# Three early input loads of a graph and expert kernel, issued from ScalarE's queue in place of SyncE's

## Chip, cores and metric

The kernel runs as one program on the 8 cores of one Trainium2 chip. The metric is the device time of the slowest core in microseconds (us). The cores don't talk to each other: each computes its own 512 of the 4096 output rows and reads all of x and x2, and its own rows of adj, from device memory.

## What is computed

x and x2 are 4096x128, adj is 4096x4096. The reference, cut to what matters:

```
ax1 = adj @ layernorm(x);  ax2 = adj @ x2            # both scaled by (2 + eps)
h1, h2 = three layers relu(h @ W.T + b) of each      # 128 wide
x  = x + concat(h1, h2) @ Wm.T + bm
x  = x + shared_mlp(ln(x)) + top-2 of 4 expert MLPs  # gated by a softmax
```

Nearly two thirds of the time is the first line, two products of a 512x4096 block (a core's share of adj) with a 4096x128 matrix. The last two lines are called the tail here.

## The kernel before, in words

**Tiling.** The 4096 nodes are 8 groups of 512. Of each group g there is a tile of x, a tile of x2 (each 128 partitions x 4 x 128, 256 KB) and two chunks of adj. A chunk is two pieces of 128x512 (256 KB each). The four chunks of groups 0 and 1 are loaded piece by piece (`CUT = 4`), the later ones whole, 512 KB at a time. In this text a00 and a01 are the pieces of chunk 0, a10 and a11 of chunk 1 (group 0), a20 to a31 those of chunks 2 and 3 (group 1); x(g) and x2(g) are the tiles of group g.

**Splitting.** To reach float32 accuracy, every operand is split in a high part (rounded to fp32r) and a low part (the rest), and every product is three matmuls: high by high (line 768), high x or x2 tile by low order of it (771), low adj by high (774). ScalarE (ACT) makes the high parts: `split_x2` (line 375), `split_piece` (380), `split_chunk` (388), `split_z` of the normalised x (402). VectorE (DVE) makes the low parts: lines 494 (a piece), 500 (a chunk), 535 (x2), 540 (normalised x, `z_lo`). x is normalised first: DVE takes statistics of x(g) (525, then 509 and 511), GpSimd (POOL) turns them into `rstd` and `shift` (334 to 351), ACT applies them in four instructions (`normalise_x`, 395).

**Order of the work.** Each engine's order is written out by hand. ACT: x2(0), a00, normalise 0, a01, z_hi(0), a10, a11, x2(1), a20, a21, a30, a31, normalise 1, z_hi(1), x2(2), then group by group. DVE: statistics 0, x2(0), a00, a01, a10, statistics 1, a11, z_lo(0), x2(1), a20, a21, statistics 2, a30, a31, statistics 3, z_lo(1), x2(2), then group by group. TensorE (PE), for groups 0 and 1: 12 matmuls of x2 with the group's four pieces, then, once `z_lo_ready` has counted the group, 12 matmuls of x with the same pieces. From group 2 on x2 and x alternate chunk by chunk. Before its first piece PE runs 13 matmuls on an idle tile (line 779), and two after each piece of chunk 0.

**Loads.** All loads are issued by SyncE (SP), on one queue, in this order: x(0), x2(0), a00, a01, a10, a11, x(1), x2(1), a20, a21, x(2), a30, a31, x2(2), x(3), and so on. None of them waits for anything: every tile has a place of its own in SBUF. Each has its own semaphore (`x_landed[g]`, `x2_landed[g]`, `cut_landed[c]`, `adj_landed[c]`). ACT begins with a table load, which an activation of one column (`warm`, line 406) calls for.

Of the kernel before, what the change touches and what calls it, by code (L numbers as in the profile page):

```python
# [104 lines left out]
def gnn_moe_kernel(nc, adj, x, own_x, x2, weights, w_exp2_in, bias_cols, bias_bc, bias_rows, consts, out):  # L105
# [12 lines left out]
    with ExitStack() as ctx:  # L118
# [3 lines left out]
        def sem(name):  # L122
            return ctx.enter_context(nc.semaphore(name))


        def shared_home(name, raw_name, shape):

            sb(f"{name}_home", shape)
            offset = nc.sbuf_base - 4 * math.prod(shape[1:])
            return (nc.alloc_sbuf_tensor_at(raw_name, shape, F32, offset=offset),  # L130
                    nc.alloc_sbuf_tensor_at(name, shape, F32R, offset=offset))

        z_hi = sb("z_hi", [P, 2, NODES, P], F32R)
        z_raw, z_lo = shared_home("z_lo", "z_raw", [P, 2, NODES, P])
# [68 lines left out]
        x_landed = [sem(f"x_landed{g}") for g in range(XG)]  # L203
        x2_landed = [sem(f"x2_landed{g}") for g in range(XG)]
# [34 lines left out]
        x_rows = x.rearrange("(b p t) f -> b p (t f)", p=P, t=T)  # L239
        x2_rows = x2.rearrange("(b p t) f -> b p (t f)", p=P, t=T)  # L240
# [10 lines left out]
        def by_tile(ap):  # L251
            return ap.rearrange("p (t f) -> p t f", f=P)

        def x_rows_of(z, v, g):

            return z[:, v, T * g:T * (g + 1), :]
# [12 lines left out]
        @block.sync  # L269
        def _(sp):  # L270
            def load_x(g):
                sp.dma_start(x_rows_of(z_raw, 0, g), by_tile(x_rows[g])).then_inc(x_landed[g], 16)

            def load_x2(g):
                sp.dma_start(x_rows_of(z_raw, 1, g), by_tile(x2_rows[g])).then_inc(x2_landed[g], 16)

            def load_piece(c, k):
                sp.dma_start(adj_raw[:, c, k * ROWS:(k + 1) * ROWS],
                             adj[:, c * CCOLS + k * ROWS:c * CCOLS + (k + 1) * ROWS]
                             ).then_inc(cut_landed[c] if k == 0 else adj_landed[c], 16)  # L280

            def load_chunk(c):
                if c < CUT:
                    for k in range(CW):
                        load_piece(c, k)
                else:
                    sp.dma_start(adj_raw[:, c, :], adj[:, c * CCOLS:(c + 1) * CCOLS]).then_inc(adj_landed[c], 16)

            load_x(0)
            load_x2(0)  # L290
            load_chunk(0)
            load_chunk(1)
            load_x(1)
            load_x2(1)
            load_chunk(2)
            load_x(2)
            load_chunk(3)
            load_x2(2)
            load_x(3)
            for g in range(BY_BRANCH, XG):  # L300
                load_chunk(CPG * g)
                if g + 2 < XG:
                    load_x(g + 2)
                load_chunk(CPG * g + 1)
                if g + 1 < XG:
                    load_x2(g + 1)
            sp.dma_start(bbc[:], bias_bc.partition_broadcast(P)).then_inc(const_landed, 16)
            sp.dma_start(bcol[:], bias_cols).then_inc(const_landed, 16)
            sp.dma_start(brow[:], bias_rows).then_inc(const_landed, 16)
            sp.dma_start(cst[:], consts).then_inc(const_landed, 16)  # L310
            conv_cols, other_cols = slice(0, W_SHARED2 * P), slice(W_SHARED2 * P, W_COLS)
            sp.dma_start(w_plain[:, conv_cols], weights[:, conv_cols]).then_inc(conv_weights_landed, 16)
            sp.dma_start(w_plain[:, other_cols], weights[:, other_cols]).then_inc(weights_landed, 16)
            sp.dma_start(x_bias[:], own_x.rearrange("(p t) f -> p (t f)", t=T)).then_inc(own_x_landed, 16)
            sp.dma_start(w_exp2[:], w_exp2_in).then_inc(weights_landed, 16)
            out_rows = out.rearrange("(p t) f -> p t f", t=T)
            for part in halves:
                sp.wait_ge(out_ready[part.half], 1)
                sp.dma_start(out_rows[:, part.ts, :], by_tile(y[:, part.cols])).then_inc(stored, 16)
            sp.wait_ge(stored, 32)  # L320

        @block.gpsimd
        def _(pool):
# [41 lines left out]
            def half_inverse_std(part, _):  # L365
                plus_eps(0, part.ts, half_stats[part.half], half_var[part.half], 1)
                inverse_std(0, part.ts, half_var[part.half], half_rstd[part.half], 1)
# [4 lines left out]
        def _(act):  # L372
            def split_x2(g):
                act.wait_ge(x2_landed[g], 16)
                nc.scalar.activation(x_rows_of(z_hi, 1, g), x_rows_of(z_raw, 1, g), ACT.Copy).then_inc(x2_hi_ready, 1)  # L375
# [28 lines left out]

            act.wait_ge(warm_ready, 1)
            nc.scalar.activation(warm[:, 0:1], warm[:, 1:2], ACT.Exp)

            split_x2(0)
            split_piece(0, 0)
# [31 lines left out]
            def conv_input(part, _):  # L441
                act.wait_ge(dve_setup, 3)
                act.wait_ge(agg_done[0][part.half], 1)
                scaled_sum(part).then_inc(conv_in[0][part.half], 1)

            def partial(part, _):

                act.wait_ge(dve_setup, 3)
                act.wait_ge(agg_done[0][0], 1)
                scaled_sum(part).then_inc(partial_ready[0], 1)  # L450
# [39 lines left out]
        def _(dve):  # L490
# [125 lines left out]
            def partial(part, _):  # L616

                dve.wait_ge(agg_done[1][0], 1)
                scaled_sum(part).then_inc(partial_ready[1], 1)
# [9 lines left out]
            def merge(part, _):  # L629

                dve.wait_ge(merge_mm[part.half], 1)
                dve.wait_ge(x_bias_ready, 1)
                nc.vector.tensor_tensor(x1[:, part.cols], ps(MERGE_BANK, part), x_bias[:, part.cols], ALU.add
                                        ).then_inc(x1_ready[part.half], 1)
# [363 lines left out]
```

## Time and profile before

| | us |
|---|---|
| median of 2 runs (84.34 and 84.46) | 84.4 |
| the profiled execution, time | 84.32 |
| its span on the slowest core, core 2 | 82.5 |
| span of the other cores | 81.6 to 82.4 |
| PE, DVE, ACT, POOL busy in that span | 75.7, 55.4, 52.0, 27.7 |

The span goes from the first to the last instruction of a core; 1.8 us of the profiled execution's time lie around it. Times in rows are us from the start of the core's span. "SPq" is SyncE issuing a transfer. In the timeline a matmul's duration overlaps that of the next, so the pace is read from the starts. "Granted clock" 1.00 is TensorE at 2.4 GHz, 0.50 is 1.2 GHz. A transfer's time "to landing" counts from its issue to its last part.

### The profile page before, as it was taken

To read this page: it belongs to the slowest core of one execution; us is meant where nothing else is said; L and a number is where in the kernel's file an instruction comes from. 1 tells how busy PE (TensorE), PEld (TensorE's weight loads), DVE (VectorE), ACT (ScalarE), POOL (GpSimd) and SP (SyncE) were. 2 spreads that over 40 slices of the span, in tenths; PEclk is the share of its full clock that TensorE was granted. 3 is DMA by queue.
4 is the path that set the end of the run, shared out by engine and by line. 5 is a ranking of instruction groups with operands and counts; after the bars stand their busy time and mean duration, and the time that the engine had idled before them with its cause. 6 is when DMAs were issued, how large, how long until landed. Compare 5 with 4: busy or idle time off the path is not lost.

```text
span 82.5 us, 1220 instructions; the slowest of 8 cores (81.6 to 82.5 us)
## 1 busy us (share of the span) xinstructions
PE 75.7 (92%) x383; PEld 57.6 (70%) x383; DVE 55.4 (67%) x181; ACT 52.0 (63%) x103; POOL 27.7 (34%) x49
## 2 busy tenths in 40 slices
PE   4993689999899999999999999999999999999970
PEld 1330247687688888888888888999974795966760
DVE  1080359999998999999876978216376558556250
ACT  6030998499799999899899970043312439496400
POOL 5035002939997078493700000790004030000000
PEclk9999956999999999999999999999999999999999
DMA  0898999999999999999999971000000000000011
GB/s 12 265 186 154 310 319 302 348 355 220 365 308 345 334 343 268 372 329 283 305 298 284 341 303 70 8 4 0 0 0 0 0 0 0 0 8 0 4 64 64
DMA packets 6515, 14.79 MB, mean 179 GB/s; under 512 B 862, under 2 KB 1516, under 8 KB 6508
## 3 DMA queue, kind: packets, MB, share of 16 engines
q1 hardware_dynamic: 6508, 14.71, 57.8%
q8 instruction: 3, 0.05, 0.2%
q14 instruction: 4, 0.03, 0.1%
HBM read 14.44 MB, written 0.26 MB: 178 GB/s over the span
## 4 chain that ended last, share of the span: by engine, by line
PE 67%; DVE 14%; DMA 8%; ACT 5%; POOL 1%; SPq 1%; issue 1%
PE banks L768 15%; PE banks L771 14%; PE banks L774 14%; DMA adj_raw<-in_adj_dram 8%; PE banks L825 5%; DVE adj_lo L494 4%; PE banks L924 4%; DVE stats L525 3%; PE banks L891 3%; PE banks L839 2%; ACT adj_hi L380 2%; PE banks L854 2%; ACT z_raw L395 2%; PE banks L856 1%; DVE z_lo L540 1%; PE banks L855 1%
## 5 line engine op out<-in xcount | busy, mean ns | idle before, releaser
L768 PE MATMUL banks<-adj_hi,z_hi 128*128 128x512 f32 (+1 forms) x72 | 28.2, 392 | 2.7 <-ACT adj_hi L380 2.4
L771 PE MATMUL banks<-adj_hi,z_lo 128*128 128x512 f32 (+1 forms) x72 | 26.7, 371 | 0.0
L774 PE MATMUL banks<-adj_lo,z_hi 128*128 128x512 f32 (+1 forms) x72 | 26.7, 371 | 0.0
L768 PEld LDWEIGHTS banks<-adj_hi,z_hi 128*128 128x128 f32 x72 | 13.8, 192 | 7.3 <-issue 3.1
L435 ACT ACTIVATE work<-banks,bcol 128x256 f32<-128x256 f32 x22 | 9.7, 474 | 10.2 <-PE banks L825 6.5
L500 DVE TENSOR_TENSOR adj_lo<-adj_raw,adj_hi 128x1024 fp32r<-128x1024 f32 x12 | 14.6, 1221 | 1.6 <-ACT adj_hi L388 1.6
L774 PEld LDWEIGHTS banks<-adj_lo,z_hi 128*128 128x128 f32 x72 | 13.8, 191 | 2.8 <-DVE adj_lo L494 0.6
L771 PEld LDWEIGHTS banks<-adj_hi,z_lo 128*128 128x128 f32 x72 | 13.9, 193 | 2.2
L334 POOL TENSOR_TENSOR var<-mv,eps 128x4 f32<-128x4 f32 (+1 forms) x10 | 4.5, 448 | 27.5 <-DVE mv L511 27.5
L395 ACT ACTIVATE z_raw<-z_raw,shift,rstd 128x128 f32<-128x128 f32 x32 | 13.1, 480 | 0.5 <-POOL shift L351 0.5
L388 ACT ACTIVATE adj_hi<-adj_raw 128x1024 fp32r<-128x1024 f32 x12 | 12.4, 1049 | 0.7 <-DMA adj_raw<-in_adj_dram 0.7
L340 POOL TENSOR_TENSOR rstd<-var,mhalf 128x4 f32<-128x4 f32 (+1 forms) x10 | 10.8, 1079 | 0.2
L525 DVE BATCH_NORM_STATS2 stats<-z_raw 128x6 f32<-128x128 f32 x32 | 6.9, 275 | 2.9 <-DMA z_raw<-in_x_dram 2.9
L779 PE MATMUL banks<-idle 128*128 128x512 bf16 x17 | 7.4, 602 | 1.2 <-DVE idle L567 1.2
L494 DVE TENSOR_TENSOR adj_lo<-adj_raw,adj_hi 128x512 fp32r<-128x512 f32 x8 | 5.3, 679 | 4.6 <-ACT adj_hi L380 4.6
L825 PE MATMUL banks<-work,w_plain 128*128 128x256 f32 x28 | 7.8, 389 | 0.2
L380 ACT ACTIVATE adj_hi<-adj_raw 128x512 fp32r<-128x512 f32 x8 | 4.9, 625 | 4.4 <-DMA adj_raw<-in_adj_dram 4.3
L375 ACT ACTIVATE z_hi<-z_raw 128x512 fp32r<-128x512 f32 x8 | 5.0, 620 | 2.4 <-DMA z_raw<-in_x_dram 2.4
L540 DVE TENSOR_TENSOR z_lo<-z_raw,z_hi 128x512 fp32r<-128x512 f32 x8 | 5.4, 670 | 0.8 <-ACT z_hi L402 0.8
L825 PEld LDWEIGHTS banks<-work,w_plain 128*128 128x128 f32 x28 | 4.6, 190 | 1.4 <-ACT work L435 0.7
L535 DVE TENSOR_TENSOR z_lo<-z_raw,z_hi 128x512 fp32r<-128x512 f32 x8 | 5.5, 681 | 0.0
L346 POOL TENSOR_TENSOR neg_mean<-zero,mv 128x4 f32<-128x4 f32 x8 | 5.4, 681 | 0.0
(87 smaller groups left out, 86.5 us busy)
## 6 DMA issues: line engine op xcount, KB each, us to landing
adj_raw<-in_adj_dram SPq DMA_DIRECT2D x12, 512.0 KB, 15.0
z_raw<-in_x_dram SPq DMA_DIRECT2D x16, 256.0 KB, 10.1
adj_raw<-in_adj_dram SPq DMA_DIRECT2D x8, 256.0 KB, 7.9
w_plain<-in_weights_dram SPq DMA_DIRECT2D x1, 640.0 KB, 13.6
w_plain<-in_weights_dram SPq DMA_DIRECT2D x1, 512.0 KB, 15.1
x_bias<-in_own_x_dram SPq DMA_DIRECT2D x1, 256.0 KB, 14.9
out_dram<-y SPq DMA_DIRECT2D x2, 128.0 KB, 1.7
cst<-in_consts_dram SPq DMA_DIRECT2D x1, 201.0 KB
```

What stands on the lines that cost most here:

```text
L340: nc.gpsimd.tensor_tensor(rstd[:, slot, ts], var[:, slot, ts], mhalf[:, ts], ALU.pow).then_inc(rstd_sem, 1)
L388: nc.scalar.activation(adj_hi[:, c % HI_RING, :], adj_raw[:, c, :], ACT.Copy).then_inc(adj_hi_ready, 1)
L395: last = nc.scalar.activation(rows, rows, ACT.Identity, scale=rstd[:, g, t:t + 1], bias=shift[:, g, t:t + 1])
L435: return nc.scalar.activation(dst, src, ACT.Relu, bias=bcol[:, bias_col:bias_col + 1])
L494: nc.vector.tensor_tensor(adj_lo[:, c, cols], adj_raw[:, c, cols], adj_hi[:, c % HI_RING, cols].bitcast(F32), ALU.subtract).then_inc(adj_l ...
L500: nc.vector.tensor_tensor(adj_lo[:, c, :], adj_raw[:, c, :], adj_hi[:, c % HI_RING, :].bitcast(F32), ALU.subtract).then_inc(adj_lo_ready, 1)
L525: last = nc.vector.bn_stats(stats[:, g, t, :], z_raw[:, 0, T * g + t, :])
L768: nc.tensor.matmul(dst, zh, ah, start=start, stop=False)
L771: nc.tensor.matmul(dst, zl, ah, start=False, stop=False)
L774: return nc.tensor.matmul(dst, zh, al, start=False, stop=stop)
L779: nc.tensor.matmul(banks[:, 7, :], idle[:, 0:P], idle[:], start=True, stop=True)
L825: return nc.tensor.matmul(dst, wtile(w_plain, k), rhs, start=start, stop=stop)
```

## The change

SP no longer issues x(1), x2(1) and x(2). ACT issues these three, in this order, on its own queue, right after its table load and the one-column activation, ahead of `split_x2(0)`.

```diff
@@ SP
             load_x2(0)
             load_chunk(0)
             load_chunk(1)
-            load_x(1)
-            load_x2(1)
             load_chunk(2)
-            load_x(2)
             load_chunk(3)
             load_x2(2)
             load_x(3)
@@ ACT
             act.wait_ge(warm_ready, 1)
             nc.scalar.activation(warm[:, 0:1], warm[:, 1:2], ACT.Exp)
+            nc.scalar.dma_start(x_rows_of(z_raw, 0, 1), by_tile(x_rows[1])).then_inc(x_landed[1], 16)
+            nc.scalar.dma_start(x_rows_of(z_raw, 1, 1), by_tile(x2_rows[1])).then_inc(x2_landed[1], 16)
+            nc.scalar.dma_start(x_rows_of(z_raw, 0, 2), by_tile(x_rows[2])).then_inc(x_landed[2], 16)
 
             split_x2(0)
             split_piece(0, 0)
```

SyncE at the head of its program before (L272 loads an x tile, L275 an x2 tile, L278 a piece of adj, L287 a whole chunk):

```order
L272 DMA z_raw<-in_x_dram 128x512
L275 DMA z_raw<-in_x_dram 128x512
L278 DMA adj_raw<-in_adj_dram 128x512 x4
L272 DMA z_raw<-in_x_dram 128x512
L275 DMA z_raw<-in_x_dram 128x512
L278 DMA adj_raw<-in_adj_dram 128x512 x2
L272 DMA z_raw<-in_x_dram 128x512
L278 DMA adj_raw<-in_adj_dram 128x512 x2
L275 DMA z_raw<-in_x_dram 128x512
```

The same place of SyncE after the change:

```order
L272 DMA z_raw<-in_x_dram 128x512
L275 DMA z_raw<-in_x_dram 128x512
L278 DMA adj_raw<-in_adj_dram 128x512 x8
L275 DMA z_raw<-in_x_dram 128x512
L272 DMA z_raw<-in_x_dram 128x512
```

All eight pieces of adj now stand in a row; the three tiles that stood between them are gone from this queue.

ACT at the head of its program after the change (its lines are three lower than before, so L372 is line 375 of before, L377 is 380, L392 is 395, L399 is 402):

```order
L403 ACT_TABLE_LOAD
L403 ACTIVATE warm<-warm 128x1
L404 DMA z_raw<-in_x_dram 128x512
L405 DMA z_raw<-in_x_dram 128x512
L406 DMA z_raw<-in_x_dram 128x512
L372 ACTIVATE z_hi<-z_raw 128x512
L377 ACTIVATE adj_hi<-adj_raw 128x512
L392 ACTIVATE z_raw<-z_raw,shift,rstd 128x128 x4
L377 ACTIVATE adj_hi<-adj_raw 128x512
L399 ACTIVATE z_hi<-z_raw 128x512
L377 ACTIVATE adj_hi<-adj_raw 128x512 x2
```

The three transfers are new between the one-column activation and the first split; what follows stands as before. PE and DVE have the same instructions in the same order.

## Rows read from the trace of the kernel before

**Rows 1.** Spans and granted clock of the slowest core and of core 4.

```profile
core 2: 82.5 us, clock 0.977
...
core 4: 82.2 us, clock 1.000
```

**Rows 2.** Windows of core 2: length, busy time, granted clock, DMA share, GB/s.

```profile
1.50:3.40 1.90, 1.90 (x6) 0.66 (x5) 0.00 (x0) 0.72 (x2) 0.14 (x2) 1.00 0.69 180
...
5.00:8.00 3.00, 1.95 (x5) 0.44 (x3) 0.98 (x6) 0.23 (x1) 1.79 (x4) 1.00 0.90 140
8.00:12.00 4.00, 2.68 (x8) 1.39 (x8) 1.47 (x3) 3.85 (x9) 0.00 (x0) 0.81 1.00 311
12.00:15.00 3.00, 3.00 (x10) 1.72 (x8) 2.97 (x13) 2.28 (x4) 1.06 (x2) 0.68 0.97 291
...
30.00:55.00 25.00, 25.00 (x126) 21.34 (x125) 19.56 (x43) 18.75 (x34) 10.90 (x14) 1.00 0.78 250
```

**Rows 3.** Chain of waits of core 2 up to 22 us: start, us, what.

```profile
1.65 6.48 DMA adj_raw<-in_adj_dram
...
8.15 0.63 ACT adj_hi L380
8.78 1.54 ACT z_raw L395 x4
...
11.92 0.69 DVE adj_lo L494
...
20.54 0.58 DVE z_lo L540
...
21.17 0.50 PE banks L768
```

**Rows 4.** Timeline of ACT on core 2: start, us, what, idle time before it.

```profile
2.03 0.20 ACT L406 ACTIVATE warm<-warm 128x1 f32<-128x1 f32 x1
4.60 0.63 ACT L375 ACTIVATE z_hi<-z_raw 128x512 fp32r<-128x512 f32 x1 [2.37 <-DMA z_raw<-in_x_dram]
...
11.27 1.13 ACT L380 ACTIVATE adj_hi<-adj_raw 128x512 fp32r<-128x512 f32 x2
...
16.39 0.63 ACT L380 ACTIVATE adj_hi<-adj_raw 128x512 fp32r<-128x512 f32 x1 [0.16 <-DMA adj_raw<-in_adj_dram]
```

**Rows 5.** Transfers of core 2, issued at 2.12, 2.59, 3.06, 3.54, 4.01: us to landing.

```profile
adj_raw<-in_adj_dram SPq DMA_DIRECT2D x1, 256.0 KB, 6.7
...
adj_raw<-in_adj_dram SPq DMA_DIRECT2D x1, 256.0 KB, 7.4
...
adj_raw<-in_adj_dram SPq DMA_DIRECT2D x1, 256.0 KB, 7.5
...
z_raw<-in_x_dram SPq DMA_DIRECT2D x1, 256.0 KB, 8.1
...
z_raw<-in_x_dram SPq DMA_DIRECT2D x1, 256.0 KB, 8.3
```

**Rows 6.** Timeline of SyncE's queue on core 2: start, us, what.

```profile
0.74 0.38 SPq L272 DMA_DIRECT2D z_raw<-in_x_dram  x1
...
19.57 1.99 SPq L272 DMA_DIRECT2D z_raw<-in_x_dram  x1
```

**Rows 7.** Timeline of core 4, ACT, DVE and PE: the same steps as in rows 3.

```profile
6.26 0.63 ACT L380 ACTIVATE adj_hi<-adj_raw 128x512 fp32r<-128x512 f32 x1 [1.50 <-DMA adj_raw<-in_adj_dram]
...
9.64 1.28 ACT L380 ACTIVATE adj_hi<-adj_raw 128x512 fp32r<-128x512 f32 x2
...
12.11 0.63 ACT L375 ACTIVATE z_hi<-z_raw 128x512 fp32r<-128x512 f32 x1 [1.18 <-DMA z_raw<-in_x_dram]
...
20.30 0.50 PE L768 MATMUL banks<-adj_hi,z_hi 128*128 128x512 f32 x1 [0.94 <-DVE z_lo L540]
```

**Rows 8.** Transfers a01 and a10 of core 4, issued at 2.12 and 2.59: us to landing.

```profile
adj_raw<-in_adj_dram SPq DMA_DIRECT2D x1, 256.0 KB, 6.4
...
adj_raw<-in_adj_dram SPq DMA_DIRECT2D x1, 256.0 KB, 7.0
```

## The prediction

> **What bounds the kernel now.** I read the spans of the cores first, then the page's engine shares, then PE by windows, then the chain of waits up to the point from which PE never stops, and last the transfers that this chain begins with.
>
> The cores end within 0.9 us of one another, core 2 last at 82.5 and core 4 at 82.2 [rows 1]. PE is the bound of most of it: from 30 to 55 us it is busy 25.00 of 25.00 us at full clock [rows 2]. Its last stop before that is at 21.17 us, when it starts on the x matmuls of group 1 after a wait for z_lo(1) [rows 3]. On core 4 the same restart is at 20.30 us, after 0.94 us of idle time [rows 7]. I call it the restart. From it to the end of the span there are 82.5 - 21.17 = 61.3 us on core 2 and 82.2 - 20.30 = 61.9 us on core 4. The changed instructions all lie ahead of the restart, so the question is only by how much it moves.
>
> What sets the restart is the chain in rows 3. It begins with the transfer of a00, which lands at 8.13 us. ACT splits it at 8.15, normalises x(0) in four instructions, splits a01, makes z_hi(0) and splits a10 at 11.27 [rows 3, 4]: 3.12 us from a00 to a10, with no idle time between them. DVE takes a10 at 11.92 and then works through its list to z_lo(1) at 20.46 (the chain shows it at 20.54, after the one ahead has ended) without a stop: 8.54 us. PE follows 0.71 us later. So DVE's list, not the late transfers of a20 to a31, is what ends last; a31 was split on ACT at 16.39 [rows 4], and normalise, z_hi(1) take 2.3 us from there, so z_lo(1) could have started at about 19.3.
>
> The landings of core 2 follow from the chain (a00) and from issue and time to landing [rows 3, 5]: a00 8.1, a01 8.8, a10 10.0, a11 10.6, x(1) 11.6, x2(1) 12.3. Two others, x(0) and x2(0), are ahead of them, so these are the 3rd to the 8th transfer of 256 KB. The DMA engines are 0.90 busy at only 140 GB/s from 5 to 8 us, and 1.00 busy at 311 GB/s from 8 to 12 [rows 2]: no free share in either. The three moved tiles are needed late: ACT took x2(1) after a11, and DVE wants x(1) for statistics 1 behind a10, which it took at 11.92 [rows 3], when x(1) had landed. The one wait that an early tile would remove is ACT's 1.18 us for x2(1) on core 4 [rows 7], and that is off the chain, since DVE was behind.
>
> **The change part by part.**
>
> Removed from SP: three issues. They stood behind a11, so they held back neither a00 nor a01, a10, a11, and the data runs far behind the issues (a11 issued at 3.06, landed at 10.6). Worth nothing at this place; from a20 on the SP issues come earlier, but ahead of a31 the DMA engines must move the same 13 tiles and pieces as before, so a31 lands when it did. Zero.
>
> Added on ACT: three issues behind the one-column activation, which ends at 2.23 us [rows 4]. An issue took 0.38 us on SP at the start and up to 1.99 us later on [rows 6]. With 0.4 each, ACT is free at 3.4, under cover of its 2.37 us of idle time before x2(0) at 4.60 [rows 4]. With 2 us each it would be free at 8.2, x2(0)'s split would move there and a00's to 8.8, still ahead of where I put a00 below. I take zero, from the nearest row, 0.38.
>
> Moved: the data. Traffic began between 1.1 and 1.2 us after the first issue at 0.74: the first stretch with data, 1.5 to 3.4, has 0.69 of the engines' time, 1.3 us of its 1.9 [rows 2]. So ACT's tiles start at about 2.23 + 1.1 = 3.4 us. By then 180 GB/s times 1.9 us = 0.34 MB have moved, 1.3 of the 256 KB units. To a00's last byte SP's queue still has 3 - 1.3 = 1.7 units to go. How the engines share themselves between two queues no row shows. The bounds: ACT's tiles move only in gaps, and a00 keeps 8.15; or all three go ahead of a00, and it is the 6th transfer, at 10.6. Below the first end there is no gain, since nothing ahead of a00 goes away. I take equal shares, the middle: 1.7 units of ACT's beside 1.7 of SP's, so a00 lands where 1.3 + 3.4 = 4.7 units are through. Between the 4th landing (8.8) and the 5th (10.0) that is 9.6 us. Likewise a10, before the 5th, now comes when all three tiles are through too, as the 8th: 12.3.
>
> The Trainium skill has the same picture: by DMA: Bandwidth & Descriptors, "Queues, rings and completion order", each DMA engine takes turns packet by packet between the queues that have work for it. By that rule the sum is the one with equal shares; the two bounds would need another way of serving. Its section "Issuing engines are not separate DMA queues" says that a second issuing engine saves only the sequencer's issue time, which would make every gain here zero; no row of one queue can show either.
>
> Now the chain, core 2. a00 split at 9.6, a10 at 9.6 + 3.12 = 12.7 (landed at 12.3, so it doesn't wait), DVE takes it 0.65 later at 13.4, z_lo(1) 8.54 later at 21.9, restart 0.71 later at 22.6, end 22.6 + 61.3 = 83.9. That is +1.4 us.
>
> Core 4, whose a00 was split at 6.26 after a wait for it [rows 7]: x2(1), its 8th, landed at about 12.1 (ACT took it there after its wait), so a10 now lands there. Its a01 and a10 landed at 8.5 and 9.6 [rows 8], so a00, about halfway between the 4th and the 5th unit, comes at 9.0, and 9.0 + 3.12 = 12.1 says the same. a10's split moves from 9.64 to 12.1, DVE takes it 0.65 later, z_lo(1) is 8.54 behind at 21.3, restart 22.0, end 22.0 + 61.9 = 83.9. The same end by another step: the split of a10 is 2.5 us later, the restart 1.7, because here z_lo(1) had 0.7 us of room.
>
> Sum: +1.4 us on the span, 84.32 + 1.4 = 85.7 us. The profiled execution is 0.1 under the median of 84.4, so against the median it is +1.3 us, 1.5%. A measurement of this kernel tells about 2% from no change, 1.7 us: 86.1 and 82.7 are the limits. The forecast is inside, near the upper one.
>
> **Rivals.**
>
> A. ACT's tiles get more than half. For it: they are small in number and their queue is empty, while SP's is full. At the end of that range all three pass ahead of a00. Core 2: a00 10.6, a10 split 13.7, DVE 14.4, z_lo(1) 22.9, restart 23.6, end 84.9. Time 86.7; on core 4 the rest is 0.6 us longer and the transfers are 0.4 us ahead (a10 at 9.6 against 10.0), so 86.9. It is slower by over 2% as soon as a00 on core 2 lands after 9.9. Against it: a strict order between two queues would be needed for the far end.
>
> B. ACT's tiles cost nothing. For it: from 5 to 8 us the engines move 140 GB/s where they can move 311 [rows 2], so half their time goes into something else than bytes, and a second queue might use it. Then a00, a10 and all pieces land as before, a20 to a31 up to 3 units earlier, and DVE's list still sets the restart: core 2 stays at 82.5, the time at 84.3. At best core 2 does as core 4 does, 82.2 or a little less, so 84.0. Against it: the share is 0.90, so the engines count as busy while they are slow. That the change does nothing to the time is this same case.
>
> C. The clock. PE's first piece comes later, so it idles longer between its warm-up and a00. On core 2 the granted clock was 0.81 and 0.68 in 8 to 15 us [rows 2], that is 3.4 us at 1.2 GHz, while core 4 had 1.000 throughout [rows 1]. On core 2 it cost nothing, as PE waited for DVE afterwards with 0.3 us to spare. If such a stretch lies where PE has its backlog instead (16.5 to 22 in the new kernel), it loses half of 3.4, less the 0.3: 1.4 us on top, 87.1 us. Against it: nothing but the shift of 1.4 us separates the stretches.
>
> D. Faster by over 2%. It would need the restart of core 2 at 19.6. The 0.71, 8.54, 0.65 and 3.12 us behind a00 would put a00 at 6.6 then, and no byte ahead of a00 is taken away.
>
> **How the numbers follow.** Forecast, equal shares, 84.9 to 86.3: chance 0.57. A beyond that, 86.3 to 86.9: 0.15. B, 84.0 to 84.9: 0.17. C: 0.08. D: 0.03. The range that leaves out no more than 2 in 10 is 84.3 to 86.8: it takes in most of B and of A. Over 86.1 lie about 0.07 of the forecast's share, A's 0.15 and C's 0.08: slower by over 2% 0.30. Faster by over 2% 0.03, so within 2% 0.67.
>
> **What would show it.** Right: in the new trace a00 lands between 9 and 10 us on core 2 (on the others at 8.4 to 9.2 where it was 6 to 7), x(1) lands before a01, a31 still at about 16.4; ACT has 3 issues between 2.2 and 3.5; DVE takes a10 at 12.8 to 13.4 and runs to z_lo(1) in 8.5 us; the restart is at 21.9 to 22.7; from there to the end 61.3 to 61.9 as before. Wrong: a00 where it was (B); a10's split later than 13.2 (A); PE still working through its backlog at the restart, with a clock under 1 after 15 us (C); or ACT's issues reaching past 8 us.

## The result

| | before | changed |
|---|---|---|
| median, measured together | 84.58 us (10 runs) | 86.08 us (11 runs) |
| range of the runs | 84.21 to 87.8 | 85.93 to 86.76 |
| ratio, 95% interval | | 1.0184 [1.0145, 1.0223] |
| span of the slowest core in the profile | 82.5 us | 84.3 us |

The changed kernel is slower by 1.8%, 1.6 us on the median of before, where the forecast had 1.3 us and 85.7. The interval goes from 1.5 to 2.2%, so on which side of 2% the loss lies stays open. Some executions of any of these kernels take a few per cent longer than its others; the ratios and intervals here leave them out, the medians and ranges do not. The spans:

```profile
core 0: 84.3 us, clock 0.959
...
core 2: 84.3 us, clock 0.980
...
core 4: 83.4 us, clock 0.980
```

The chain of waits of core 2 up to the restart (start, us, what), against [rows 3]:

```profile
1.64 8.29 DMA adj_raw<-in_adj_dram
...
9.96 0.63 ACT adj_hi L377
10.59 1.54 ACT z_raw L392 x4
...
13.72 0.69 DVE adj_lo L494
...
22.34 0.58 DVE z_lo L540
...
22.97 0.50 PE banks L768
```

The chain has the same links. a00 lands at 9.93 us instead of 8.13, and every link after it is 1.8 us later: the split of a00 at 9.96 for 8.15, DVE's a10 at 13.72 for 11.92, the restart at 22.97 for 21.17. From the restart to the end it is 84.3 - 22.97 = 61.3 us, as before. So on this core the whole of the loss lies ahead of a00's split.

What had not been expected is on ACT and SP, core 2 (timeline; ACTq is ACT issuing a transfer), against [rows 4, 6]:

```profile
0.73 1.28 ACT L403 ACT_TABLE_LOAD   x1 [0.73 <-PEq L983]
0.91 0.39 ACTq L404 DMA_DIRECT2D z_raw<-in_x_dram  x1
1.33 0.45 ACTq L405 DMA_DIRECT2D z_raw<-in_x_dram  x1
1.81 0.45 ACTq L406 DMA_DIRECT2D z_raw<-in_x_dram  x1
2.03 0.20 ACT L403 ACTIVATE warm<-warm 128x1 f32<-128x1 f32 x1
6.69 0.63 ACT L372 ACTIVATE z_hi<-z_raw 128x512 fp32r<-128x512 f32 x1 [4.46 <-DMA z_raw<-in_x_dram]
```

The three issues stand behind the table load and the activation in the program, and yet go out at 0.91, 1.33 and 1.81 us, beside the table load and ahead of the activation. The transfers of core 2 to landing, in the order of their issue: x(0) and, of ACT's queue, x(1); x2(0); x2(1); a00; x(2):

```profile
z_raw<-in_x_dram SPq DMA_DIRECT2D x1, 256.0 KB, 3.3
z_raw<-in_x_dram ACTq DMA_DIRECT2D x1, 256.0 KB, 4.6
z_raw<-in_x_dram SPq DMA_DIRECT2D x1, 256.0 KB, 5.5
z_raw<-in_x_dram ACTq DMA_DIRECT2D x1, 256.0 KB, 6.3
adj_raw<-in_adj_dram SPq DMA_DIRECT2D x1, 256.0 KB, 8.3
z_raw<-in_x_dram ACTq DMA_DIRECT2D x1, 256.0 KB, 8.3
```

With the issues at 0.74, 0.91, 1.17, 1.33, 1.64 and 1.81 they land at 4.1, 5.5, 6.7, 7.6, 9.9 and 10.1: in the order of issue, whichever queue they are on. a00 has become the 5th transfer. x2(0) is late too (its split at 6.69 for 4.60), which no term of the forecast had.

### The profile page after: what moved, and what is told of

Its sections match the earlier page's. It is cut to its first block, busy times and chain, and to the rows that moved or that the text cites. A ratio compares the mean times of both kernels' runs of the same rounds, so it can differ in the third digit from the quotient of the medians.

```text
span 84.3 us, 1220 instructions; the slowest of 8 cores (83.1 to 84.3 us)
## 1 busy us (share of the span) xinstructions
PE 74.2 (88%) x383; PEld 57.3 (68%) x383; DVE 55.5 (66%) x181; ACT 51.7 (61%) x103; POOL 28.8 (34%) x49
## 4 chain that ended last, share of the span: by engine, by line
PE 66%; DVE 14%; DMA 10%; ACT 4%; POOL 1%; SPq 1%; issue 1%
PE banks L768 14%; PE banks L774 14%; PE banks L771 14%; DMA adj_raw<-in_adj_dram 10%; PE banks L825 5%; DVE adj_lo L494 4%; PE banks L924 4%; DVE stats L525 3%; PE banks L891 3%; PE banks L839 2%; ACT adj_hi L377 2%; PE banks L854 2%; ACT z_raw L392 2%; PE banks L856 1%; DVE z_lo L540 1%; PE banks L855 1%
## 5 line engine op out<-in xcount | busy, mean ns | idle before, releaser
L392 ACT ACTIVATE z_raw<-z_raw,shift,rstd 128x128 f32<-128x128 f32 x32 | 13.1, 481 | 2.3 <-POOL shift L348 2.3
L337 POOL TENSOR_TENSOR rstd<-var,mhalf 128x4 f32<-128x4 f32 (+1 forms) x10 | 11.2, 1125 | 0.2
L372 ACT ACTIVATE z_hi<-z_raw 128x512 fp32r<-128x512 f32 x8 | 4.9, 618 | 4.5 <-DMA z_raw<-in_x_dram 4.5
L779 PE MATMUL banks<-idle 128*128 128x512 bf16 x17 | 6.0, 506 | 1.2 <-DVE idle L567 1.2
L343 POOL TENSOR_TENSOR neg_mean<-zero,mv 128x4 f32<-128x4 f32 x8 | 6.4, 800 | 0.0
L377 ACT ACTIVATE adj_hi<-adj_raw 128x512 fp32r<-128x512 f32 x8 | 4.7, 623 | 2.6 <-DMA adj_raw<-in_adj_dram 2.6
```

The costliest lines, as they stand in the source:

```text
L337: nc.gpsimd.tensor_tensor(rstd[:, slot, ts], var[:, slot, ts], mhalf[:, ts], ALU.pow).then_inc(rstd_sem, 1)
L343: nc.gpsimd.tensor_tensor(neg_mean[:, g], zero[:], mv[:, g, :, 0], ALU.subtract).then_inc(neg_ready, 1)
L392: last = nc.scalar.activation(rows, rows, ACT.Identity, scale=rstd[:, g, t:t + 1], bias=shift[:, g, t:t + 1])
```

## Experiments

The theory at first: the loss is the bytes that pass ahead of a00 and a10, and the queue they are on doesn't matter. The rival: using a second queue costs in itself. Four kernels, measured together.

**ACT's issues wait for the activation.** The moment of issue moved to what the forecast had assumed.

```diff
-            nc.scalar.activation(warm[:, 0:1], warm[:, 1:2], ACT.Exp)
+            nc.scalar.activation(warm[:, 0:1], warm[:, 1:2], ACT.Exp).then_inc(warm_done, 1)
+            act.wait_ge(warm_done, 1)
```

> ACT waits for its one-column activation to end before it issues the three transfers, so they go out at about 2.25 us instead of 0.91. Theory (what costs is the bytes that pass ahead of a00 and a10, the queue doesn't matter): x2(0) lands near its old 4.6 again, a00 is the 4.7th unit instead of roughly the 5.5th, some 0.3 to 0.6 us earlier than in the changed kernel; ratio to before 1.011 to 1.017. Rival (the second queue in itself costs): ratio as in the changed kernel, 1.018, whatever the moment of issue.

Measured: 1.0063 [1.0024, 1.0103]. The rival is out, and so is the theory's number: the lower end of its range was 1.011. On core 2 the transfers a00 (issued by SP at 1.65), a01 (2.12) and x(1) (by ACT at 2.26), us to landing:

```profile
adj_raw<-in_adj_dram SPq DMA_DIRECT2D x1, 256.0 KB, 4.5
...
adj_raw<-in_adj_dram SPq DMA_DIRECT2D x1, 256.0 KB, 7.1
...
z_raw<-in_x_dram ACTq DMA_DIRECT2D x1, 256.0 KB, 7.2
```

a00 lands at 6.2, ahead of everything of ACT's. x(1) lands at 9.4, just behind a01 at 9.2. Only a10 and the pieces after it have ACT's tiles ahead of them. Equal shares between the two queues from 1.1 us after ACT's first issue on, as the forecast had them, would have had x(1), with nothing before it on its queue, far ahead of a01.

**SP alone, in the order of the changed kernel.**

```diff
             load_x(0)
+            load_x(1)
             load_x2(0)
-            load_chunk(0)
-            load_chunk(1)
-            load_x(1)
-            load_x2(1)
-            load_chunk(2)
+            load_x2(1)
+            load_piece(0, 0)
             load_x(2)
+            load_piece(0, 1)
+            load_chunk(1)
+            load_chunk(2)
             load_chunk(3)
```

> No second queue: SP alone issues in the order in which the tiles landed in the changed kernel: x(0), x(1), x2(0), x2(1), a00, x(2), a01, a10, a11, a20 to a31. Theory (bytes ahead): a00 lands at 9 to 10 us on all cores, DVE's list starts 1.5 to 2 us later, ratio 1.015 to 1.022 as in the changed kernel. Rival (the second queue in itself costs): a00 is at most half as late, ratio 1.00 to 1.01.

Measured: 1.0211 [1.0166, 1.0257], an interval that holds the 1.0184 of the change. One queue in this order loses as much as two, so the order alone is enough for the whole loss.

**ACT's issues behind the split of x2(0).** The three lines stand behind `split_x2(0)` instead of ahead of it.

> ACT issues the three transfers behind the split of x2(0), at about 4.6 us or later. Theory (bytes ahead): a00 lands about as before (6 to 8.3 us), a01 and a10 share with the three tiles; the split of a10 is then held by its own landing at about 11.5 to 12.3 on ACT, ratio 1.003 to 1.014. Rival (the second queue in itself costs): ratio 1.018 as in the changed kernel.

Measured: 1.0251 [1.0179, 1.0323], far above the theory's range; the interval just reaches the rival's 1.018. The theory missed what a late issue does when SP has nothing of its own between the pieces. On core 2, SP's piece issued just before, and x(1), issued at 4.29, us to landing; below it ACT's timeline on core 5:

```profile
adj_raw<-in_adj_dram SPq DMA_DIRECT2D x1, 256.0 KB, 8.4
z_raw<-in_x_dram ACTq DMA_DIRECT2D x1, 256.0 KB, 8.6
```

```profile
10.51 1.14 ACT L377 ACTIVATE adj_hi<-adj_raw 128x512 fp32r<-128x512 f32 x2
16.66 0.63 ACT L372 ACTIVATE z_hi<-z_raw 128x512 fp32r<-128x512 f32 x1 [5.01 <-DMA z_raw<-in_x_dram]
```

On core 2 x(1) lands at 12.9, behind a00 to a20 and 0.5 us behind a21, since SP had issued all of these first. x2(1) comes later still: on core 5 ACT, whose list has it ahead of a20, stands still for 5.01 us with a20 landed at 11.5, and z_lo(1) begins only at 22.8. Issued on a second queue in order to be early, the tiles came later than in the kernel before, where x(1) landed at 11.6.

**Only x(1) on ACT's queue.** Its line goes from SP to ACT; x2(1) and x(2) stay on SP.

> Only x(1) goes to ACT's queue; x2(1) and x(2) stay on SP at their old places. Theory (bytes ahead): one unit of 256 KB ahead of a00, 0.8 to 1.1 us on a00 and on the whole chain of most cores, ratio 1.007 to 1.013: about half of the three tiles, of which roughly 2.5 passed a00. Rival (the second queue in itself costs, whatever it carries): 1.018.

Measured: 1.0137 [1.0084, 1.0191], over the theory's 1.013 by its middle but not by its interval; the rival's 1.018 lies inside the interval as well. It tells the two apart poorly; the run before (the order alone) and the next one (the second queue alone) do that.

From here on the theory was another: transfers come through in the order of issue, whichever queue they are on. It was put to a test of its own, with the clock and with DVE's list.

**ACT's issues at their old turn.**

```diff
             nc.scalar.activation(warm[:, 0:1], warm[:, 1:2], ACT.Exp)
+            act.wait_ge(idle_ready, 1)
+            nc.scalar.activation(work[:, 0:2, :], idle[:].unsqueeze(1).to_broadcast([P, 2, ROWS]), ACT.Copy
+                                 ).then_inc(warm_done, 1)
+            act.wait_ge(warm_done, 1)
```

> ACT's three issues are held until about 3.3 us (one dummy activation of 128x1024 ahead of them, and a wait for it), so that they come behind the issue of a11 at 3.06 on SP and next to a20 at 3.5. New theory (the DMA engines serve both queues in the order of issue): x(1) lands 7th, behind a11; a00 6 to 8.1, a10 at 9 to 10, ratio 0.996 to 1.004, as before, although the second queue is used. Rival (two queues share equally from the moment the second has work, the forecast's assumption): x(1) lands ahead of a10, which comes at 11.5 or later; ratio 1.008 to 1.015.

Measured: 1.0025 [0.9993, 1.0057]. On core 2 x(1) was issued at 3.21, behind a11 at 3.06; the last SP piece before it and x(1):

```profile
adj_raw<-in_adj_dram SPq DMA_DIRECT2D x1, 256.0 KB, 8.3
z_raw<-in_x_dram ACTq DMA_DIRECT2D x1, 256.0 KB, 8.2
```

Both land at about 11.4. All three tiles travel on ACT's queue, as in the changed kernel, and the loss is gone. The interval holds 1. The second queue in itself costs nothing that can be measured here.

**A longer warm-up of PE.** `WARM_UP = 13` becomes 21 in the changed kernel.

> The changed kernel with 21 idle matmuls ahead of the first piece instead of 13, so that PE stays busy until about 10.4 us. Theory (DVE's list sets the restart, the clock costs nothing): no stretch or a shorter one at the lower clock, restart unchanged near 22.9, ratio to before 1.014 to 1.022 as for the changed kernel. Rival (the lower clock is part of the loss): restart earlier, ratio 1.010 or less.

Measured: 1.0205 [1.0166, 1.0243]. The spans and clocks, and the restart of core 4 by its chain of waits:

```profile
core 4: 84.1 us, clock 1.000
core 5: 83.7 us, clock 1.000
```

```profile
22.19 0.59 DVE z_lo L540
...
22.82 0.50 PE banks L768
```

A core that was never at 1.2 GHz, with a00 split at 9.79, restarts at 22.82, right behind z_lo(1): as late as core 2 of the changed kernel. The lower clock, which in the changed kernel showed on all eight cores (0.956 to 0.980), is no part of the loss. That the stretches at 1.2 GHz cost nothing holds, though, only as long as DVE's list ends last, as the next run shows.

**Statistics of x(1) early.** In the changed kernel `x_stats(1)` and `x_moments(1)` go ahead of `split_piece(0, 0)` on DVE.

> The changed kernel, but DVE takes the statistics of x(1), which lands at 4 to 6 us there, ahead of a00 instead of behind a10. Theory (DVE's list from a10 to z_lo(1) sets the restart): the list is 1.24 us shorter, z_lo(1) starts 1.24 us earlier, about 21.1 where a00 is at 9.9; ratio 1.018 less 0.015, 1.000 to 1.008. Rival (another thing ends last right behind: ACT's z_hi(1) behind a31 at 16.4 to 17, or PE's backlog of 25 matmuls from z_lo(0) on): less than half of it comes back, ratio 1.010 or more.

Measured: 1.0114 [1.0074, 1.0153]: 0.7% came back where the theory wanted 1.5. The middle is the rival's; the interval just reaches the theory's 1.008. The reason is in two cores of the same run (windows: length, then busy time and number of instructions of PE, of its weight loads, of DVE, ACT and POOL, then granted clock, DMA share, GB/s; core 0 first, then core 4, then their spans):

```profile
14.00:16.50 2.50, 2.50 (x8) 1.80 (x6) 2.50 (x5) 2.50 (x6) 0.00 (x0) 0.54 1.11 315
```

```profile
14.00:16.50 2.50, 2.50 (x13) 2.04 (x12) 2.50 (x7) 1.99 (x5) 0.00 (x0) 1.00 1.03 383
```

```profile
core 0: 83.8 us, clock 0.959
...
core 4: 81.7 us, clock 0.975
```

PE is busy throughout on both, but core 0 gets 8 matmuls through in 2.5 us at nearly half the clock where core 4 gets 13. With DVE's list shorter, PE's backlog between z_lo(0) and the restart (12 matmuls of x for group 0, 12 of x2 for group 1) ends last on core 0, and its beginning is at 1.2 GHz. On core 4, in this window at 2.4 GHz, DVE's list is still last, by about 0.2 us: from a10 at 12.30 to z_lo(1) at 19.61 it takes 7.31 us for the 8.54, and the core ends at 81.7. Of the 2.1 us between the two cores, 0.9 are a00's, split at 9.47 on core 0 and at 8.54 on core 4; the other 1.2 are PE's backlog.

**Statistics of x(2) early too.** As the run before, and `x_stats(2)`, `x_moments(2)` between a00 and a01.

> As the run before, and DVE also takes the statistics of x(2) between a00 and a01, where it is idle, instead of behind a21. Theory (DVE's list): a further 1.2 us off the list, but now PE's backlog and ACT's z_hi(1), which can't start before about 19.3, end last: restart at about 21.0 to 21.4, ratio 0.994 to 1.004. Rival (the list alone): the full 1.2 us more, ratio 0.985 to 0.993.

Measured: 1.0122 [1.0084, 1.0159], nothing further. Both expectations missed. On core 1, the slowest of its profile, PE had no stop behind its first piece at 10.5 us: the backlog ended last again, on a core whose mean clock was 0.959.

**Both early, and the longer warm-up.** `WARM_UP = 21` in that kernel.

> The run with two statistics early, with 21 idle matmuls instead of 13. There PE had no stop from 14.5 us on and worked through its backlog at the lower clock until 16.2 on five cores; those cores ended at 82.5 to 83.6, the one in the run with one early statistics whose clock was back at 12.8 ended at 81.7. Theory (with DVE's list cut, the lower clock is what ends last): ratio 0.990 to 1.003 against before, 0.010 to 0.02 less than the same kernel with 13. Rival (a00's landing at 8.5 to 9.9 is the floor whatever comes behind it): ratio 1.008 to 1.014 as with 13.

Measured: 1.0060 [1.0037, 1.0083], outside the ranges of theory and rival both. That is 0.6% less than with 13, where the theory wanted at least 1.0; the two were measured in different rounds, each against the kernel before, and their intervals just don't touch. The fastest core of its profile and the slowest, and a window of the slowest:

```profile
core 1: 81.8 us, clock 0.999
...
core 4: 83.9 us, clock 0.980
```

```profile
12.00:16.30 4.30, 3.91 (x10) 2.13 (x11) 3.81 (x14) 4.30 (x10) 2.29 (x4) 0.60 0.94 282
```

Core 4 had its stretch at 1.2 GHz later now, 0.60 of the clock from 12 to 16.3 us, into the beginning of the backlog (z_lo(0) at 15.5), and a00 came at 10.5 there. The longer warm-up moves the stretch and doesn't take it away on six of the eight cores. How much of the remaining 0.6% is the clock and how much a00 was not separated.

**DVE's order alone, in the kernel before.** `x_stats(1)`, `x_moments(1)` go behind `split_z(0)`, `x_stats(3)`, `x_moments(3)` behind `split_x2(2)`; the loads are untouched.

> The kernel before with its loads untouched; on DVE the statistics of x(1) stand behind z_lo(0) instead of ahead of a11, and those of x(3) behind x2(2) instead of ahead of z_lo(1). Theory (DVE's list sets the restart): PE's backlog can start 1.2 us earlier and z_lo(1) is 1.2 us nearer; ACT's z_hi(1) behind a31 and the shift of x(1), now later, hold z_lo(1) at 19.4 to 19.9. Restart 20.1 to 20.7 on all cores, core 2's kind of delay gone: ratio 0.990 to 0.999. Rival (the later statistics of x(1) come back as a wait of ACT for shift(1), and those of x(3) as one further on): ratio 1.000 to 1.006.

Measured: 1.0064 [1.0036, 1.0092], slower: the theory is out, and the rival's 1.000 to 1.006 fits. The two moves were not tried one at a time. The chain of waits of core 1 shows the way from the later statistics:

```profile
13.97 0.79 DVE stats L525 x4
...
16.46 1.43 POOL rstd L340
...
18.26 1.67 ACT z_raw L395 x4
19.95 0.64 ACT z_hi L402
...
20.62 0.69 DVE z_lo L540
```

The shift of x(1) comes through POOL at 18.2, ACT waits for it, and z_lo(1) starts at 20.62, no earlier than on core 2 of the kernel before. A second, short stop of PE (0.17 us) follows at 26.2, for z_lo(2). No kernel tried here beats the one before.

## Why the prediction was right, and where a step failed

- **What bounds.** Right. DVE's list from a10 to z_lo(1) set the restart before and after, and took the same time: 13.72 to 22.26 us is 8.54 again. From the restart to the end there are 61.3 us on core 2; core 4 had 61.3 for the 61.9 assumed.
- **SP's issues removed: zero.** Right: a31 was not the last thing, and with ACT's issues at the old turn the time is that of before.
- **ACT's issues: no time on ACT.** Right, with 0.39, 0.45 and 0.45 us each under cover of its wait. But their moment was wrong: 0.91 us, not 2.23, and the first packet of ACT's queue moved at 2.75, not 3.4. This is the first step that failed. I took a transfer that stands behind an activation in the program to go out behind it. With the moment forced to 2.26 us the loss was 0.6%.
- **Equal shares from 1.1 us after the issue.** The second step that failed, and a mechanism, not a size: the issue decides when a transfer gets its turn. On all eight cores the landings followed the order of issue over both queues, in the changed kernel and in three others with other moments of issue; at most two neighbours changed places. In the changed kernel x(1), x2(0) and x2(1) land ahead of a00, and x(2) 0.2 us behind it; in bytes all three tiles of ACT's had gone by, for all 432 packets of its queue stand in the window up to 9.93 us. The forecast had 1.7 tiles there. Its sum also counted bytes moved as if they were transfers landed, and the two differ: a00 came when the 5th transfer of the kernel before had (9.94), not with the 6th at 10.6, which all three tiles ahead of it would have meant by that sum. The errors nearly cancelled, and the nearness of the number is in part luck: 9.6 us forecast for core 2, 9.93 measured; 9.0 forecast for core 4, split at 9.08. With order of issue and 2.23 us nothing would have landed ahead of a00, and the loss would have been that of the first experiment.
- **The chain behind a00.** Right on core 2: 3.12 us to a10 forecast, 9.96 to 13.07 measured on ACT; restart 22.97 for 22.6. Core 4 restarted at 22.10, forecast 22.0, and ended at 83.4, forecast 83.9. Its a10, which the forecast had landing at 12.1, landed at 11.2 and was held until 12.20 by ACT's list, so the restart came out the same by another way.
- **The size.** 1.8 us on the span for 1.4. The 0.4 us are a00 on core 2, split at 9.96 for 9.6, and little else. On the other cores a00 landed at 8.8 to 9.9, forecast 8.4 to 9.2; core 0's went from 6.1 to 9.9, and that core ended as late as core 2.
- **Rivals.** B, tiles for nothing in the slow stretch from 5 to 8 us, is out: a00 came later. In that stretch core 2 moved 246 GB/s for the 140 of before, but 282 with one queue in the changed order, so the second queue is not needed for it. C, the clock, is out for this change: the stretch was there on all cores, and a core without it was as late. A's end, 86.7, was not reached, though all of ACT's bytes went ahead as it had them.

The Trainium skill, DMA: Bandwidth & Descriptors, "Queues, rings and completion order", has each DMA engine take turns packet by packet between queues with work. The trace agrees with it once both queues' packets are moving. The evidence is core 2 of the kernel with ACT's issues at their old turn, from 9 to 13 us (queue, packets, MB, share of the DMA engines; q1 is SP's queue, q10 ACT's):

```profile
q1 hardware_dynamic: 390, 0.71, 55.7%
q10 hardware_dynamic: 360, 0.66, 46.7%
```

Such counts would also come from whole tiles in alternation, but the landings come in pairs, one of each queue: 11.35 and 11.41, 12.71 and 12.89, 14.00 and 14.17 us. On one queue x(1) and x2(1) were 0.7 us apart [rows 5]. What the forecast lacked is the time before: with x(1) issued at 3.21, all packets from 3.2 to 7.3 us are SP's:

```profile
q1 hardware_dynamic: 432, 0.79, 92.3%
```

ACT's first packet moved 4.1 us after its issue there, 5.2 after in the run behind the split of x2(0), 2.2 after with the issues at 2.26, and 1.8 after in the changed kernel. On core 2 the wait grew with what SP had issued ahead; what holds the transfer back no run here shows. By its section "Issuing engines are not separate DMA queues", a second issuing engine saves only issue time. The trace agrees: 1.0025 with the order kept on two queues, 1.0211 with one queue in the other order.

## What to carry to other kernels

A transfer moved to another engine's queue took, in each of the four orders tried here, the place that its moment of issue gave it among all transfers. So write down the issue times of both queues, sort them, and see what now stands ahead of the first transfer that somebody waits for. Where the DMA engines are full, a tile made early makes another late, and it pays only if the early one has a waiter that ends last. And when the list of work that ends last is cut, look at the clock of the engine that comes next: stretches at 1.2 GHz that were free under the old bound are not free under the new one.

## What the hardware showed that I had not expected

- A transfer written behind ACT's table load and an activation was issued at 0.91 us, while the table load ran from 0.73 to 2.01 and the activation began at 2.03. A wait on the activation's semaphore put it at 2.26.
- Two queues, one order: on core 2 x(1) landed 2nd, 5th, 7th or 9th when it was issued at 0.91, 2.26, 3.21 or 4.29 us, the place that it had among the issues.
- With the three tiles on ACT, eight pieces in a row took SP 5.32 us to issue on core 2 (1.64 to 6.96), a mean of 0.67 us for the 0.43 of the first of them. ACT's issues were slower later on too: its third took 0.45 us at 1.81 and 1.25 us at 5.46. What slows them was not tried by itself.
